# Two banks for the layer-2 sums, a later rank product and a moved scatter in a fused graph-convolution and mixture-of-experts kernel

## The diff under test

Layer 2 of even tiles accumulates in the upper half of bank RB, which the rank products use from its start, and odd tiles stay in bank Y. So layer 2 of tile j waits for the combine of tile j - 2 where it waited for that of j - 1, and an even one also waits until VectorE has read the last rank product (`place_ready`, `run_ready`). The rank product is issued behind the second tile of its phase where it stood between the two, and waits for the combine of the last even tile. In GpSimd's program the first four scatters of a step are written at the end of the fourth phase where they stood at the start of the next, and the sends per phase are 3, 3, 2 where they were 2, 3, 3.

```diff
--- before.py
+++ after.py
@@ -227,6 +227,16 @@
 
         def per_graph(bank, lo, hi):
             return bank[:, :].rearrange("p (t w) -> p t w", w=2 * P)[:, :, lo:hi]
+
+        def Y_of(j):
+
+            return RB[:, 2 * P:4 * P] if j % 2 == 0 else Y[:, 0:2 * P]
+
+        def ranks_before(j):
+
+            k = phase_of.get(j + 1, KP + 4)
+            own = 1 if k % N == 3 and 7 <= k < KP + 4 else 0
+            return len([i for i in range(7, min(k, KP + 3) + 1) if i % N == 3]) - own
 
 
         def place_of(j):
@@ -499,19 +509,19 @@
             sent = 0
             for k in range(KP + 4):
                 s = (k - 7) // N
-                if k % N == 0 and s >= 0:
-                    scatter(s, range(SOON))
                 if k % N == 0 and k >= N:
                     norm_pow(k // N - 1)
                     if s >= 0:
                         scatter(s, range(SOON, T))
                 if k % N == 1 and k >= N and k // N + 1 < S:
                     degree_pow(k // N + 1)
-                for _ in range([0, 2, 3, 3][k % N]):
+                for _ in range([0, 3, 3, 2][k % N]):
                     if phase_of.get(sent + 2, KP + 4) < k:
                         send_out(sent)
                         sent += 1
-            scatter(S - 1, range(T))
+                if k % N == 3 and k >= 7:
+                    scatter((k - 7) // N, range(SOON))
+            scatter(S - 1, range(SOON, T))
             for j in range(sent, J):
                 send_out(j)
             for k in range(RING):
@@ -882,10 +892,10 @@
                     dve.wait_ge(o_ready, j)
                 if j >= NO:
                     dve.wait_ge(out_sent[j % RING], 16 * ((j - NO) // RING + 1))
-                nc.vector.scalar_tensor_tensor(o_part[:, :], Y[:, 0:P], xj[:, m, GLO:GLO + 1], xj[:, m, 0:P], ALU.mult, ALU.add) \
+                nc.vector.scalar_tensor_tensor(o_part[:, :], Y_of(j)[:, 0:P], xj[:, m, GLO:GLO + 1], xj[:, m, 0:P], ALU.mult, ALU.add) \
                     .then_inc(o_part_ready, 1)
                 dve.wait_ge(o_part_ready, j + 1)
-                nc.vector.scalar_tensor_tensor(o[:, k, :], Y[:, P:2 * P], xj[:, m, GHI:GHI + 1], o_part[:, :], ALU.mult, ALU.add) \
+                nc.vector.scalar_tensor_tensor(o[:, k, :], Y_of(j)[:, P:2 * P], xj[:, m, GHI:GHI + 1], o_part[:, :], ALU.mult, ALU.add) \
                     .then_inc(o_ready, 1)
 
             def close_job(j):
@@ -1034,7 +1044,7 @@
                                             u_s[:, k % 2, t, :], start=True, stop=True)
                 last.then_inc(c_ps, 1)
 
-            def rank(s):
+            def rank(s, even):
 
                 if s >= 1:
                     pe.wait_ge(run_ready, s)
@@ -1043,6 +1053,8 @@
                     pe.wait_ge(consts_ready, 2)
                     pe.wait_ge(run_zeroed, 1)
                     pe.wait_ge(b1_ready, 1)
+                if even >= 0:
+                    pe.wait_ge(o_ready, even + 1)
                 pe.wait_ge(hot_ready, s + 1)
                 blocks = RB[:, 0:(T + 1) * L].rearrange("p (t l) -> p t l", l=L)
                 nc.tensor.matmul(blocks, row0[:, :], run[:, None, :].broadcast_to([P, T + 1, L]), start=True, stop=False)
@@ -1073,16 +1085,19 @@
 
             def layer2(j):
                 pe.wait_ge(gelu_done, j + 1)
-                if j >= 1:
-                    pe.wait_ge(o_ready, j)
-                else:
+                if j >= 2:
+                    pe.wait_ge(o_ready, j - 1)
+                if j % 2 == 0:
+                    pe.wait_ge(place_ready, ranks_before(j))
+                    pe.wait_ge(run_ready, ranks_before(j))
+                if j == 0:
                     pe.wait_ge(b2_spread, 48)
                     pe.wait_ge(w2_loaded, 16)
                     pe.wait_ge(ones3_ready, 2)
-                nc.tensor.matmul(Y[:, 0:2 * P], ones3_bf[:, :], b2_of(j), start=True, stop=False)
+                nc.tensor.matmul(Y_of(j), ones3_bf[:, :], b2_of(j), start=True, stop=False)
                 for i in range(2):
                     for c in range(C):
-                        last = nc.tensor.matmul(Y[:, i * P:(i + 1) * P], h[:, j % 2, i, c, :], w2_of(j, i, c),
+                        last = nc.tensor.matmul(Y_of(j)[:, i * P:(i + 1) * P], h[:, j % 2, i, c, :], w2_of(j, i, c),
                                                 start=False, stop=(i == 1 and c == C - 1))
                 last.then_inc(y_ps, 1)
 
@@ -1123,10 +1138,10 @@
                     transposes(k + 1)
                 for j in slots[k][:1]:
                     job_slot(j)
-                if k % N == 3 and k >= 7:
-                    rank((k - 7) // N)
                 for j in slots[k][1:]:
                     job_slot(j)
+                if k % N == 3 and k >= 7:
+                    rank((k - 7) // N, max([j - 1 for i in range(k + 1) for j in slots[i] if j >= 1 and j % 2 == 1], default=-1))
                 if k == N - 1:
                     pe.wait_ge(w1_loaded, 16)
                     pe.wait_ge(cols_ready, 1)
```

## The program it belongs to

```python
def reference(x, adj, W, b, alpha, gamma, beta, Wr, br, W1, b1, W2, b2):   # x, adj: 128 graphs x 128 x 128
    # graph convolution, with a residual
    n = layernorm(x)
    deg = adj.sum(-1); d = where(deg != 0, deg, 1) ** -0.5
    a = d[:, :, None] * adj * d[:, None, :] + max(alpha, 1e-10) * eye(128)
    x = x + einsum('bnf,pf->bnp', einsum('bnm,bmf->bnf', a, n), W) + b
    # 8 experts, the best 2 of each row, with a residual
    xn = (x - mean(x)) * rsqrt(var(x) + 1e-5) * gamma + beta
    top_vals, top_idx = top_k(xn @ Wr + br, 2)
    w_full = scatter(softmax(top_vals), top_idx)
    y = 0
    for e in range(8):
        h = gelu(xn @ W1[e] + b1[e])                # 128 -> 256
        y = y + (h @ W2[e] + b2[e]) * w_full[..., e, None]
    return x + y
```

## Baseline

| | |
|---|---|
| median of 3 runs | 556.31 us (555.22 to 559.37) |
| the profiled execution, its span | 555.11 us, 553.4 us |
| busy in the span: TensorE matmuls, weight loads | 480.0 us (87%), 450.4 us (81%) |
| VectorE, ScalarE, GpSimd | 376.6 us (68%), 388.2 us (70%), 361.2 us (65%) |
| GpSimd's sends `out_dram<-o,xj` (L446) | 156 of 989 ns, 98.6 us idle before them, 70.6 us of it until `o` was ready |
| GpSimd's scatters `pair_lists<-x1e,row_no` (L438) | 128 of 979 ns, 53.2 us idle before them, 30.9 us of it "issue" |
| first matmul of a layer 2, given weights, `Y<-wj,ones_bf` (L1082) | 128 of 273 ns, 21.1 us idle before them, 20.8 us of it until `o` (L888) was ready |

### One profiled run, no edit

How to read it: one execution, slowest core, us unless ns; L and a number is a source line. 1 busy time by engine, 2 the same in 40 slices (tenths; PEclk the granted TensorE clock), 3 DMA queues, 4 the chain that set the end, 5 groups by cost and what they waited for, 6 DMA issues and landing times. The chain is left out here.

```text
span 553.4 us, 16020 instructions
## 1 busy us (share of the span) xinstructions
PE 480.0 (87%) x3834; PEld 450.4 (81%) x3834; DVE 376.6 (68%) x1912; ACT 388.2 (70%) x1635; POOL 361.2 (65%) x380
## 2 busy tenths in 40 slices
PE   5887667688899898999889999986979999999990
PEld 5756556477899898999789999976979999999980
DVE  3668878886899897897978988777434444444430
ACT  2767767568598887988796988854656766766750
POOL 2614888854878787878878787777764444444441
PEclk9777877779899999999998999999899999999996
DMA  8929543197978989898977959598899888878000
GB/s 232 241 66 239 146 118 113 43 287 228 348 255 299 303 260 357 243 362 246 367 235 263 337 180 354 164 358 279 262 295 289 266 254 258 273 223 265 12 3 7
DMA packets 113060, 129.07 MB, mean 233 GB/s; under 512 B 15730, under 2 KB 75537, under 8 KB 112968
## 3 DMA queue, kind: packets, MB, share of 16 engines
q1 hardware_dynamic: 103120, 110.30, 64.8%
q0 software_dynamic: 9088, 17.60, 9.0%
q10 hardware_dynamic: 760, 0.15, 0.1%
HBM read 105.97 MB, written 23.84 MB: 235 GB/s over the span
## 5 line engine op out<-in xcount | busy, mean ns | idle before, releaser
L446 POOL DMA_INDIRECT out_dram<-o,xj x156 | 154.3, 989 | 98.6 <-DVE o L888 70.6
L606 ACT ACTIVATE h<-H,wj 128x128 f32<-128x128 f32 x512 | 146.5, 371 | 52.1 <-PE H L1063 49.8
L438 POOL DMA_INDIRECT pair_lists<-x1e,row_no x128 | 125.3, 979 | 53.2 <-issue 30.9
L1063 PE MATMUL H<-xjT,wj 128*128 128x128 f32 x1024 | 138.1, 279 | 0.0
L1085 PE MATMUL Y<-wj,h 128*128 128x128 f32 x1024 | 137.2, 277 | 0.0
L1063 PEld LDWEIGHTS H<-xjT,wj 128*128 128x128 f32 x1024 | 127.3, 195 | 0.0
L1085 PEld LDWEIGHTS Y<-wj,h 128*128 128x128 f32 x1024 | 126.4, 194 | 0.5
L885 DVE SCALAR_TENSOR_TENSOR o_part<-Y,xj 128x128 f32<-128x128 f32 x156 | 54.3, 348 | 94.1 <-PE Y L1085 77.8
L572 ACT ACTIVATE squares<-x1e 128x128 f32<-128x128 f32 x128 | 50.6, 404 | 34.6 <-DVE x1e L734 34.6
L899 DVE TENSOR_SCALAR xs_j<-xj 128x128 f32<-128x128 f32 x156 | 46.4, 297 | 28.0 <-DMA xj<-pair_lists 27.8
L1023 PE MATMUL UB<-V,xT 128*128 128x146 f32 x256 | 49.1, 319 | 12.9 <-ACT xT L537 12.9
(11 more groups left out here) (149 smaller groups left out, 769.9 us busy)
## 6 DMA issues: line engine op xcount, KB each, us to landing
wj<-w_table SPq DMA_DIRECT2D x256, 289.0 KB
xj<-pair_lists SPq DMA_DIRECT2D x156, 70.0 KB
xt<-in_x_dram SPq DMA_DIRECT2D x32, 256.0 KB, 5.7
at<-in_adj_dram SPq DMA_DIRECT2D x32, 256.0 KB, 5.8
out_dram<-o,xj POOLq DMA_INDIRECT x156
pair_lists<-x1e,row_no POOLq DMA_INDIRECT x128
pair_lists<-pad_rows SPq DMA_DIRECT2D x29, 70.0 KB, 3.5
W_raw<-in_L_ffn_W_dram SPq DMA_DIRECT2D x1, 1024.0 KB, 8.0
```

What stands on the lines that cost most here:

```text
L438: nc.gpsimd.indirect_dma_start(out=lists[:, :], out_offset=bass.IndirectOffsetOnAxis(ap=row_no[:, p, t:t + 1], axis=0), in_=x1e[:, p, t, : ...
L446: nc.gpsimd.indirect_dma_start(out=out_rows, out_offset=bass.IndirectOffsetOnAxis(ap=xj[:, j % NX, TOK:TOK + 1].bitcast(U32), axis=0), in_ ...
L606: last = nc.scalar.activation(h[:, j % 2, i, c, :], H[j % 2][:, n * P:(n + 1) * P], ACT.Gelu, bias=b1_of(j, i, c))
L1063: last = nc.tensor.matmul(H[j % 2][:, n * P:(n + 1) * P], w1_of(j, i, c), xjT[:, j % 2, :], start=True, stop=True)
```

## On the chip

The kernel now needs 1.0% less time.

The changed kernel took 550.99 us (median of 4 runs, 550.59 to 552.95), the kernel before 557.84 us beside it (4 runs, 555.22 to 559.38). The ratio is 0.9895, with a 95% interval of 0.9868 to 0.9921: about 1% faster. The profiled execution after took 550.59 us with a span of 548.8 us, 4.6 us less than the span before. The medians lie further apart, 6.85 us, as the runs of the kernel before spread over 4 us; what follows is the account of the two profiled executions.

A forecast was written before the change was run, and what follows sets the result against it. GpSimd was taken to pace the kernel from 165 to 375 us, and TensorE to be fully busy in the tail. About 1 us in the ramp and 1 us at the tail's start gave 556.3 - 2 = 554.3 us, range 549.5 to 559.0.

The forecast's parts named there:

- removed waits in the phases bring nothing: From 165 to 375 us, losing layer 2's 12.5 us of waits on TensorE gains nothing, as GpSimd sets the pace.
- the change to GpSimd's program changes nothing: In GpSimd's stream of scatters, powers and sends, both versions issue the same order, so nothing is gained there.
- the later rank product does no harm: At a phase's end, the rank product moves behind some 2.2 us of tile work but hardly delays VectorE's reading.
- strongest way to a slower kernel: Row numbers come 0.7 us late for GpSimd in each of eleven steps, adding 7.7 us, to 564.0 us.
- in the tail TensorE is busy 30.00 of 30 us: In the tail behind the last lists, TensorE has no idle time, so a second bank gives nothing.
- 1 us from the ramp: In the ramp before 165 us, about 1 us of layer 2's removed waiting is kept as gain.
- 1 us from the start of the tail: Where the tail begins and the last lists are awaited, about 1 us is gained.
- The one way to about 549.5 us: Freed TensorE time speeds a step's first tiles and the tail's start together, making 549.5 us possible.

## Afterwards

### Why the kernel became 1% faster, and what the prediction had right and wrong

**The main cause.** In the tail behind the last phase, layer 2, its combine on VectorE and the next layer 2 formed a loop through one bank: a layer 2 could not start before the combine had read the sums of the tile ahead. The loop took 2.08 us a tile; without it TensorE takes 2.01 us a tile, with its weight loads busy for 109.39 of 110 us. The second bank opened the loop: 57 tiles from 420 us on took 113.57 us where they had taken 118.77 us. About 4.3 us of the 5.2 us are the 0.079 us saved on each of the first 55 (2.084 us before, 2.005 us after); the other 0.9 us belong to the last two, which took 1.90 and 1.40 us where they had taken 2.08 us each. There TensorE has less left to do, but the loop was as long as ever.

With two banks in the tail alone, and everything in the phases as before, the kernel took 549.96 us against 554.93 us; with the whole change but the tail's old wait put back, 555.12 us. So the gain lies in the tail. And the loop is what it was: with a VectorE instruction moved in between the combine's halves the kernel with one bank took 559.91 us, 2.15 us a tile, and the kernel with two banks 549.99 us, 2.01 us a tile as without it. Alternating the banks without lifting the wait explains about a fifth of the gain at most: a tile then took 2.04 or 2.09 us in turn, and the 57 tiles 117.63 us.

**Right: removed waits in the phases bring nothing, as GpSimd paces them.** The prediction read from 25.1 us of gapless scatters, powers and sends per step on GpSimd that TensorE would only wait elsewhere. Layer 2's 12.5 us of waiting between 165 and 375 us went, 15.7 us of waiting for scaled rows came, and the steps stayed 25.3 us apart. That this part is worth nothing beyond the noise is shown twice: with those waits kept and two banks in the tail alone the kernel was as fast as the changed one (549.96 and 550.99 us), and with those waits removed and the tail's put back it was as slow as the kernel before (555.12 and 554.93 us). That it is GpSimd which paces the phases rests on the rows alone, as no run shortened its work.

**Right: the change to GpSimd's program changes nothing.** The change writes the same scatters and sends under other phases of a loop, but read in order from both programs GpSimd's instructions are the same one by one. So are the 380 that the two traces record.

**Right: the later rank product does no harm.** The prediction's strongest way to a slower kernel was row numbers that come late for GpSimd, 0.7 us a step. GpSimd waited for row numbers once between 165 and 375 us, 0.6 us, where it had waited 0.3 us. In the step that the prediction looked at, VectorE read the ranks at 286.99 us where it had read them at 287.11 us, as the scaling ahead of it waited for a DMA in both. That step does not stand for all: in five places VectorE waited for the ranks, 5.0 us together and up to 1.9 us, where it had not waited for them at all, but the row numbers still came in time.

**Wrong: in the tail TensorE is busy 30.00 of 30 us, so a second bank gives nothing there.** This step failed, and it carried the true gain, 5.2 us. The busy time of matmuls ran to the start of the next one, so a wait of 0.08 us before each layer 2 left no idle time in the rows, and from 430 to 525 us the list of waits had no line for TensorE. Four things in the profile before showed it all the same: the weight loads were busy for 105.77 of 110 us, not all of it; the tiles came 2.08 us apart; layer 2's weights were loaded 0.11 to 0.12 us after the second half of the combine had ended, in every one of the 57 tiles; and the last layer 2, ahead of which TensorE had no other tile's work, came 2.08 us after the one before it too, with a printed wait of 0.92 us for the combine.

**Wrong: 1 us from the ramp and 1 us from the start of the tail.** Neither came. At the end of the ramp a step's scatters began at 162.56 us where they had begun at 162.59 us, and at the first layer 2 of the remaining lists the changed kernel was 0.63 us later than the kernel before.

**Luck in the number.** The forecast of 554.3 us, some 2 us less, had the right sign from the wrong place. The measured gain is 1.05% (0.8 to 1.3%), just over the 1% that I had held likely as the limit, and it lies wholly in a stretch that I had counted as zero. The one way to about 549.5 us that the prediction named, with TensorE's freed time speeding the first tiles of a step and the start of the tail, did not happen; that 550.99 us lies inside the range is luck.

### What to carry to other kernels

A TensorE that is busy for all of a stretch may still be waiting a little before each tile. Read the distance between the same instruction of two neighbouring tiles, compare the weight loads' busy time with the stretch, and look whether an instruction starts a fixed short time after another engine's end. If so, look for a tile where the engine has less to do, such as the last: if the distance stays the same there, a loop sets it, and a second buffer at that place can be worth what the loop is longer than the engine's own work, times the number of tiles (here 0.079 us times 55, and 0.9 us at the end). The Trainium skill, "Perfetto Trace Analysis", section "Matmuls", advises to rotate independent groups of matmuls through PSUM banks so that the reading of one overlaps the next: the tail here agrees, at 2.08 us a tile with one bank and 2.01 us with two, but the same rotation brought nothing in the phases, where the steps stayed 25.3 us apart.

### What the runs showed of the hardware that I had not expected

Putting a VectorE instruction of 0.28 us between two of 0.35 us, the second of which needs the first one's result, lengthened the way from the start of the first to the start of the second by only 0.06 us, from 0.39 to 0.45 us. It started 0.09 us before the first had ended in the rows, and the second started 0.09 us before it had ended. So here an instruction's duration in the profile was not what it cost the chain; the distance of starts was.
